# Prologue rebuilt: loads by need on two queues, side work off VectorE, the first v with an fp32 bias row, dummy matmuls between the layers of the position network

## What was changed

- Loads: SyncE's loads are cut and put in another order (constants of the position network first, `out_b`, the head masks and most of `w_slot` later); x, `w_vu`, a new row `row_v` and `out_b` go out from ScalarE's queue.
- Off VectorE: the splitting of the bias rows, `dft_lo` and `dq_blocks` to GpSimd; `pbd`, `dqT`, `dA`, `dc`, `dcs` and two of the four spectra copies to ScalarE; `slot_b` and `values_w` into step 2 of the pipeline, still on VectorE. GpSimd's `vu_lo` moves from ahead of the first `vs_lo` to behind it.
- The first v takes its bias from one fp32 row by a matmul with one row of ones, where it took three bf16 rows that had been through a scratch tensor in HBM.
- TensorE: 30 matmuls of ones (128x128, bf16) at the start, 3 after each pair of transposes, 6 after the first layer's matmuls; nothing reads their result. The pieces of the first v run behind the matmuls of layers 1 and 2 (numbered from 0), in groups of 3 and 4; the `d_Wq` product comes behind layer 2, and the `d_WkT` products ahead of the spectra.

The core of the diff:

```diff
+WARM_START, WARM_TURN, WARM_LAYER = 30, 3, 6
...
-A_BANKS = (2, 3, 5, 0)
+A_BANKS = (2, 3, 4, 0)
...
+            first_pos = pos_at["out_b"].start
+            first_slot = slot_at["d_Wv"].start
+            sp.dma_start(pos_sb[:, 0:first_pos], w_pos[:, 0:first_pos]).then_inc(l_pos, 16)
+            sp.dma_start(const_sb[:, 0:P], w_const[:, 0:P]).then_inc(l_const, 16)
             sp.dma_start(lin_sb[:, :], w_lin).then_inc(l_lin, 16)
-            sp.dma_start(xT_sb[:, 0, :], xT[0]).then_inc(l_xT[0], 16)
-            sp.dma_start(vu_sb, w_vu).then_inc(l_vw, 16)
-            sp.dma_start(xT_sb[:, 1, :], xT[1]).then_inc(l_xT[1], 16)
+            sp.dma_start(dft_f_sb[:, :, :], dft_f).then_inc(l_f, 16)
+            sp.dma_start(slot_sb[:, 0:first_slot], w_slot[:, 0:first_slot]).then_inc(l_query, 16)
+            sp.dma_start(const_sb[:, P:], w_const[:, P:]).then_inc(l_masks, 16)
             sp.dma_start(dft_t_sb[:, :, :, :], dft_t).then_inc(l_t, 16)
-            sp.dma_start(slot_sb[:, :], w_slot).then_inc(l_slot, 16)
-
             sp.wait_ge(s_rows, 1)
             sp.dma_start(row_out.rearrange("a (p k) -> p a k", p=P), row_split[:, :, :]).then_inc(st_rows, 16)
+            sp.dma_start(main_sb[:, :], w_main).then_inc(l_main, 16)
+            sp.dma_start(dft_i_sb[:, :, :, :], dft_i).then_inc(l_i, 16)
+            sp.dma_start(slot_sb[:, first_slot:], w_slot[:, first_slot:]).then_inc(l_slot, 16)
             sp.wait_ge(st_rows, 16)
             sp.wait_ge(s_zero, 1)
             sp.dma_start(row_parts[0:3, :], row_out).then_inc(l_rows, 16)
...
+            def warm(n):
+
+                for _ in range(n):
+                    mm(bank[3][:, 0:P], ones_bf[:, :], ones_bf[:, :], start=True, stop=True)
...
                     if piece is None:
-                        pe.wait_ge(l_rows, 16)
-                        pe.wait_ge(s_ones, 1)
+                        pe.wait_ge(l_row_v, 16)
+                        pe.wait_ge(e_zero, 1)
                         for h in range(2):
-                            mm(bank[h][:, 0:CH], ones_bf[:, :], row_parts[:, ROW_V:ROW_V + CH],
-                               start=False, stop=True).then_inc(s_vps, 1)
+                            mm(bank[h][:, 0:CH], ones_f[0:1, :], row_v_sb, start=False, stop=True).then_inc(s_vps, 1)
                         continue
...
+            pe.wait_ge(s_ones, 1)
+            warm(WARM_START)
             pe.wait_ge(l_const, 16)
-            pe.wait_ge(l_lin, 16)
             for layer in range(4):
                 pe.wait_ge(s_pact, layer + 1)
                 for c in range(2):
                     nc.tensor.transpose(bank[7][0:R, c * P:(c + 1) * P], pact[:, c, :], ident).then_inc(s_ptr, 1)
-                if layer >= 1:
-                    first_v(1)
+                if layer == 0:
+                    pe.wait_ge(l_lin, 16)
+                warm(WARM_TURN)
                 pe.wait_ge(s_pactT, layer + 1)
                 w = lin_sb[:, layer * R:(layer + 1) * R] if layer < 3 else lin_sb[:, 3 * R:3 * R + CH]
                 for c in range(2):
                     o = bank[5 + c][:, 0:R] if layer < 3 else bank[5 + c][:, 0:CH]
                     mm(o, pactT[:, c, :], w, start=True, stop=True).then_inc(s_plin, 1)
-                if layer >= 1:
-                    first_v(2)
-
-            pe.wait_ge(l_slot, 16)
-            mm(bank[4][:, 0:S], slot("d_Wq"), slot("slotT"), start=True, stop=True).then_inc(s_dq, 1)
+                if layer == 0:
+                    warm(WARM_LAYER)
+                if layer == 1:
+                    first_v(3)
+                if layer == 2:
+                    pe.wait_ge(l_query, 16)
+                    mm(bank[4][:, 0:S], slot("d_Wq"), slot("slotT"), start=True, stop=True).then_inc(s_dq, 1)
+                    first_v(4)
+
+            pe.wait_ge(s_dqb, 1)
+            blocks = dq_blocks[:, :, :].rearrange("p h s -> p (h s)")
+            mm(bank[4][:, 0:HS], slot("d_WkT"), blocks, start=True, stop=True)
+            for c in range(2):
+                last = mm(bank[4][:, HS + c:HS + c + 1], blocks[:, c * P:(c + 1) * P], slot("d_bk"),
+                          start=True, stop=True)
+            last.then_inc(s_dA, 1)
 
             pe.wait_ge(s_coef, 1)
             pe.wait_ge(l_t, 16)
             pe.wait_ge(s_v, 1)
             for part in range(2):
                 for q in range(NQ):
+                    if part == 1 and q == 0:
+                        pe.wait_ge(s_prep, 1)
                     o = bank[A_BANKS[2 * part + q]][:, 0:CH]
                     mm(o, dft_t_sb[:, 0, part, q * P:(q + 1) * P], coef[:, 0, :], start=True, stop=False)
                     if part == 0 and q == 0:
                         pe.wait_ge(s_coef, 2)
                     mm(o, dft_t_sb[:, 1, part, q * P:(q + 1) * P], coef[:, 1, :], start=False,
                        stop=True).then_inc(s_Aps, 1)
...
+            act.dma_start(xT_sb[:, 0, :], xT[0]).then_inc(l_xT[0], 16)
+            act.dma_start(vu_sb, w_vu).then_inc(l_vw, 16)
+            act.dma_start(row_v_sb, row_v).then_inc(l_row_v, 16)
+            act.dma_start(xT_sb[:, 1, :], xT[1]).then_inc(l_xT[1], 16)
+            act.dma_start(pos("out_b"), w_pos[:, pos_at["out_b"]]).then_inc(l_out_b, 16)
             act.wait_ge(l_vw, 16)
             nc.scalar.activation(vu_hi[:, :], vu_sb, ACT.Copy).then_inc(s_whi, 1)
             leading(0, 0)
             leading(0, 1)
+            act.wait_ge(l_f, 16)
+            nc.scalar.activation(dft_hi[:, :, :], dft_f_sb, ACT.Copy).then_inc(s_dft_hi, 1)
+            act.wait_ge(l_pos, 16)
+            act.wait_ge(l_out_b, 16)
+            for c in range(2):
+                nc.scalar.activation(pbd[:, c, :], pos("out_b"), ACT.Copy,
+                                     scale=pos("decay")[:, c:c + 1]).then_inc(s_pbd, 1)
+            act.wait_ge(s_dq, 1)
+            nc.scalar.activation(dqT[:, :], bank[4][:, 0:S], ACT.Identity, bias=slot("d_bq")).then_inc(s_dqT, 1)
             v_of(0, 0)
+            act.wait_ge(s_dA, 1)
+            nc.scalar.activation(dA[:, :], bank[4][:, 0:HS], ACT.Copy)
+            nc.scalar.activation(dcs[:, :], bank[4][:, HS:HS + 2], ACT.Copy, scale=SCALE)
+            nc.scalar.activation(dc[:, :], bank[4][:, HS:HS + 2], ACT.Copy).then_inc(s_prep, 1)
...
+            for n in (1, 3):
+                act.wait_ge(s_Aps, n + 1)
+                nc.scalar.activation((A_r, A_i)[n // 2][:, n % 2, :], bank[A_BANKS[n]][:, 0:CH],
+                                     ACT.Copy).then_inc(s_Aact, 1)
...
-            for layer in range(4):
+            def root(layer):
+
                 pool.wait_ge(s_pms, layer + 1)
                 tt(pss2[:, :], pss[:, :], plus_half[:, :], ALU.pow).then_inc(s_prms, 1)
 
-            pool.wait_ge(s_whi, 1)
-            tt(vu_lo[:, :], vu_sb, vu_hi[:, :], ALU.subtract).then_inc(s_wlo, 1)
+            root(0)
+            whole = pos("rows")
+            nc.gpsimd.tensor_copy(row_split[:, 0, :], whole).then_inc(s_split, 1)
+            pool.wait_ge(s_split, 1)
+            tt(row_res[:, 0, :], whole, row_split[:, 0, :], ALU.subtract).then_inc(s_split, 1)
+            pool.wait_ge(s_split, 2)
+            nc.gpsimd.tensor_copy(row_split[:, 1, :], row_res[:, 0, :]).then_inc(s_split, 1)
+            pool.wait_ge(s_split, 3)
+            tt(row_res[:, 1, :], row_res[:, 0, :], row_split[:, 1, :], ALU.subtract).then_inc(s_split, 1)
+            pool.wait_ge(s_split, 4)
+            nc.gpsimd.tensor_copy(row_split[:, 2, :], row_res[:, 1, :]).then_inc(s_rows, 1)
+            root(1)
+            pool.wait_ge(s_dft_hi, 1)
+            tt(dft_lo[:, :, :], dft_f_sb, dft_hi[:, :, :], ALU.subtract).then_inc(s_dft_lo, 1)
+            root(2)
+            root(3)
+            pool.wait_ge(l_masks, 16)
+            pool.wait_ge(s_dqT, 1)
+            tt(dq_blocks[:, :, :], dqT[:, :].unsqueeze(1).to_broadcast([P, H, S]),
+               const("headmask").rearrange("p (h s) -> p h s", h=H), ALU.mult).then_inc(s_dqb, 1)
 
             def trailing_sum(j, p):
 
@@ -1048,6 +1100,8 @@
                 tt(vs_lo[:, :], vs_sb[:, p, :], vs_hi[:, :], ALU.subtract).then_inc(s_sumlo, 1)
 
             trailing_sum(0, 0)
+            pool.wait_ge(s_whi, 1)
+            tt(vu_lo[:, :], vu_sb, vu_hi[:, :], ALU.subtract).then_inc(s_wlo, 1)
...
-                if layer == 0:
-                    split_rows()
-                if layer == 1:
-                    for c in range(2):
-                        ts(pbd[:, c, :], pos("out_b"), pos("decay")[:, c:c + 1], None, ALU.mult)
                 if layer == 3:
                     link(tt(prd[:, :], prec[:, :], pos("decay"), ALU.mult))
                 for c in range(2):
@@ -1202,39 +1242,30 @@
                         if c == 1:
                             link(last)
                     else:
+                        dve.wait_ge(s_pbd, 2)
                         stt(coef[:, c, :], bank[5 + c][:, 0:CH], prd[:, c:c + 1], pbd[:, c, :], ALU.mult,
```

(113 more changed lines are left out.)

## What the kernel has to compute

```python
def attn(x):                                         # x: 16 x 256 x 128
    u = silu(x @ u_w + u_b)                          # 384 wide
    v = silu(x @ v_w + v_b)                          # 8 heads of 48
    h_ = pos_idx @ pos_w + pos_b                     # position network, 256 x 64
    for w, bb in ((lw0, lb0), (lw1, lb1), (lw2, lb2)):
        h_ = relu(_srms(h_)) @ w + bb                # _srms: x / (rms + 1e-8)
    coefs = relu(_srms(h_)) @ out_w + out_b          # 256 x 384
    a = concatenate([zero, pos * decay, zero])       # decay = 0.99 ** position
    tv = irfft(rfft(a, 512) * rfft(v, 512))[:256]    # a Toeplitz product along the sequence
    return (u * tv) @ o_w + o_b
x = layernorm(x + attn(x))
# then: 16 slots attend to x, one gated expert network for each slot, x attends to the slots
x = layernorm(x + ffn(x))
```

## The kernel as it stood

| | |
|---|---|
| time, median of 3 | 312.06 us |
| profiled execution: its time, its span | 311.81 us, 310.0 us |
| mean granted TensorE clock | 0.974 |
| busy: PE, DVE, ACT, POOL | 280.9, 242.1, 160.9, 170.7 us |
| first spectra matmul, first forward transform (starts) | 20.20 us, 27.89 us |
| DMA over the span | 30.66 MB, 99 GB/s |

### Profiler output for the unedited kernel

The page is one execution under the profiler, slowest core; times in us unless marked ns, Lnnn a source line. Parts: engine busy times, 40 slices in busy tenths (PEclk is TensorE's granted clock), DMA queues, the critical chain, the costliest instruction groups (busy, mean ns, idle before and its releaser), DMA issues. The chain is left out here.

```text
span 310.0 us, 6908 instructions
## 1 busy us (share of the span) xinstructions
PE 280.9 (91%) x2062; PEld 239.3 (77%) x2062; DVE 242.1 (78%) x616; ACT 160.9 (52%) x382; POOL 170.7 (55%) x228
## 2 busy tenths in 40 slices
PE   1899899999999999999999879999989779989981
PEld 0757799999999999999998768885736458777761
DVE  3786899999999999999998556764464567999971
ACT  2220446545565654555555467672467324676763
POOL 2131688888888988888898420000100433767683
PEclk9999999999999999999999999999999857999998
DMA  7456014343344343334332004542000001222231
GB/s 247 152 184 227 2 34 139 135 121 99 124 152 152 122 149 86 117 135 152 135 118 68 20 24 138 193 137 70 0 2 2 0 0 35 85 79 78 87 104 51
DMA packets 18939, 30.66 MB, mean 99 GB/s; under 512 B 2467, under 2 KB 14886, under 8 KB 18918
## 3 DMA queue, kind: packets, MB, share of 16 engines
q1 hardware_dynamic: 18918, 30.40, 30.4%
HBM read 26.19 MB, written 4.20 MB: 98 GB/s over the span
## 5 line engine op out<-in xcount | busy, mean ns | idle before, releaser
L1078 POOL TENSOR_TENSOR shared<-shared 128x768 f32<-128x768 f32 x16 | 29.4, 1840 | 11.0 <-DVE shared L1302 10.8
L1302 DVE TENSOR_TENSOR shared<-psum,A_i 128x384 f32<-128x384 f32 x64 | 32.5, 549 | 3.0 <-PE psum L555 2.4
L1072 POOL TENSOR_TENSOR shared<-shared 128x768 f32<-128x768 f32 x16 | 29.5, 1844 | 6.6 <-DVE shared L1261 5.8
L1302 DVE TENSOR_TENSOR shared<-psum,A_r 128x384 f32<-128x384 f32 x64 | 31.2, 549 | 0.3
L1080 POOL TENSOR_TENSOR shared<-shared 128x768 f32<-128x768 f32 x16 | 29.1, 1821 | 0.2
L619 PE MATMUL psum<-dft_i_sb,shared 128*128 128x128 f32 x192 | 25.4, 282 | 1.9 <-ACT shared L921 1.3
L1108 POOL TENSOR_TENSOR shared<-shared,crec 128x512 f32<-128x512 f32 x16 | 16.9, 1058 | 18.1 <-DVE crec L1450 18.1
L608 PE MATMUL psum<-main_sb,shared 128*128 128x128 f32 x192 | 25.8, 279 | 1.1 <-POOL shared L1072 1.1
L619 PEld LDWEIGHTS psum<-dft_i_sb,shared 128*128 128x128 f32 x192 | 22.6, 191 | 3.7 <-issue 2.4
L608 PEld LDWEIGHTS psum<-main_sb,shared 128*128 128x128 f32 x192 | 24.0, 191 | 1.7 <-POOL shared L1072 1.5
L921 ACT ACTIVATE shared<-psum,main_sb 128x256 f32<-128x256 f32 x48 | 19.2, 472 | 10.5 <-PE psum L597 10.5
(11 more groups left out here) (204 smaller groups left out, 803.0 us busy)
## 6 DMA issues: line engine op xcount, KB each, us to landing
exp_sb<-experts SPq DMA_DIRECT2D x16, 768.0 KB, 4.3
xT_sb<-xT SPq DMA_DIRECT2D x16, 128.0 KB, 2.2
x_sb<-x SPq DMA_DIRECT2D x16, 128.0 KB, 2.1
x_scratch<-x_sb SPq DMA_DIRECT2D x16, 128.0 KB, 1.7
tokens_in<-x_scratch SPq DMA_DIRECT2D x16, 128.0 KB, 2.0
x_sb<-x_scratch SPq DMA_DIRECT2D x16, 128.0 KB, 2.0
out<-shared SPq DMA_DIRECT2D x16, 128.0 KB, 1.7
shared<-bias SPq DMA_DIRECT2D x4, 256.0 KB, 2.6
```

The lines of the kernel that those rows point to most:

```text
L1072: tt(g_sb[:, :, :, :].rearrange("p c h n -> p c (h n)"), y_sb[:, :, :, :].rearrange("p c h n -> p c (h n)"), u_sb[:, pb, :, :], ALU.mult). ...
L1078: tt(Y_r[:, :, :], rr[:, :, :], ii[:, :, :], ALU.subtract).then_inc(s_Y, 1)
L1302: last = tt(o[:, q, :], bank[b + q][:, 0:CH], a[:, q, :], ALU.mult)
```

## Forecast, written ahead of the run

One serial chain up to the first forward transform (27.89 us) was taken to set the time: 2.0 + 0.8 + 1.4 + 2.5 - 1.2 = 5.5 us, less some 0.4 and about 0.2, predicting 307.1 us, range 304.6 to 309.8.

## Measured

Run time went up by 0.96%.

The changed kernel takes 314.89 us, the median of 4 runs (314.82 to 315.35), beside 312.05 us of the kernel before (311.71 to 312.14). The ratio is 1.0096, with a 95% interval of 1.0079 to 1.0114: slower by some 2.9 us, where a gain of 5 us was forecast.

A forecast was written before the change was run, and what follows sets the result against it.

The forecast's parts named there:

- TensorE's low clock in the prologue costs time, though the granted clock reads 1.00: Prologue: the same pair of 384-column matmuls takes 1.63 us, later 0.81; read as 1.2 GHz giving way to 2.4 GHz.
- The dummy matmuls bring the rise of the clock forward, so that layers, last matmuls and spectra run at the high level: Prologue: 2.4 GHz comes only after long busy time on TensorE; dummies should bring it forward, gaining 0.8, 1.4 and 2.5 us.
- The last layer's matmuls, 2.92 us, become 1.5: Last layer of the position network: its matmuls fall from 2.92 to about 1.5 us, a gain of 1.4 us.
- Two layers gain 0.8 us: Position network: a layer takes 3.12 us, about 0.4 less each at the double clock, 0.8 us in two layers.
- The forecast had allowed 0.2 us: Position network: GpSimd's added work between the roots may delay VectorE a little, costing about 0.2 us more.
- The v pieces and the fp32 row cost 1.2 us on the chain: Between layers 2 and 3: first v's last pieces and fp32 bias row, about 2.2 us of TensorE, some 1.2 on the chain.
- The way to no gain that the prediction called strongest: Layers: too few dummies, clock stays low, v pieces and row cost 4 us; about 312.8 us; same 0.04, slower 0.04 overall.
- The smaller loads bring layer 1 forward by 2.0 us: Start: first transposes near 4.2 instead of 6.11 us; without row splitting, layer 1 begins near 6.9 instead of 8.87, gaining 2.0.
- The spectra gain 2.5 us: Spectra before the first forward transform: 7.69 us become 5.2, sixteen instructions at 0.32 us, slot products ahead; gain 2.5 us.
- What is won or lost in the prologue is carried to the end: From the first forward transform TensorE is full and VectorE nearly so; an earlier start is carried to the end almost whole.
- the 0.4 us counted for the small copies in step 2: Pipeline step 2: small VectorE copies moved there, where VectorE has little slack, give back some 0.4 us.

## Looking back

### Why the prediction was wrong

The main cause of the measured 2.9 us is the fp32 bias row of the first v. It puts 2.92 us of TensorE work, at the engine's low level of 1.2 GHz, where the bf16 row took 0.85 us, and in the changed prologue TensorE has almost no idle time to take it: 0.26 us between 13.44 us, where layer 2's matmuls start, and the first forward transform at 31.08. With the row left out the kernel took 312.63 us, with the first v and its row as before 311.87 us, against 314.89 with the change; the kernel before took 311.92 beside those two and 312.05 beside the change. With the row moved behind the last layer's matmuls it still took 315.52 us (kernel before: 311.51): it is the work, not its place. What is left above the kernel before without the row, 0.7 us, is not clear of noise (ratio 1.0014, 0.9988 to 1.0039).

The gain that should have outweighed the row depended on TensorE's high clock, and the change did not bring that where it counted: with the row as before and enough dummies the kernel took 306.72 us, beside 311.51. The fp32 row together with that many dummies was not run. An estimate from the rows: four fp32 instructions of 384 columns took 1.55 us at the high level and the bf16 row 0.49, so it would be about 1.1 us more, some 307.8 us, inside the range that was forecast.

- **TensorE's low clock in the prologue costs time, though the granted clock reads 1.00: right.** With the first v put back the last layer's matmuls took 2.92 us under a recorded granted clock of 0.50; with more dummies they took 1.55 under 1.00. The kernel before has them at 2.92 too.
- **The dummy matmuls bring the rise of the clock forward, so that layers, last matmuls and spectra run at the high level: this is the step that failed.** With 30 at the start, 3 and 6 in the gaps the low level was in force until about 27 us in the profiled execution, later than the 24 us of before, and without any dummies the time was the same (ratio 1.0093 against 1.0096). The missing part was holding the clock more than raising it: in two other profiled executions with the same 30, 3 and 6 it did rise among the first 30 (the transposes behind them took 0.38 us instead of 0.64) and was lost by about 8 us. With 64 at the start it was lost between 13 and 14.5 us, still before the last layer; with 64, then 8 behind each pair of transposes and 10 more behind the matmuls of layers 1 and 2, it stayed. The Trainium skill, page "TensorE: Matmul & The Clock Gate", section "What's actually happening", says that "the default state is throttled, and activity releases the throttle"; the traces here agree, with 0.50 and 1.00. A sum that gives every matmul its price at the high level is right only if the high level is sure.
- **The last layer's matmuls, 2.92 us, become 1.5: no gain, 2.93 us.** With the high clock they measured 1.55.
- **Two layers gain 0.8 us: they lost 0.4.** TensorE's part kept its length, and in layer 1 VectorE's step behind the root took 1.22 us instead of 0.17, ending with GpSimd's `dft_lo`, 1.26 us, beside it. The kernel before shows the same in its last layer, 1.64 us, where GpSimd made `vu_lo`, 1.80 us. The Trainium skill, page "SBUF — State Buffer", section "SBUF: two separate sides", tells of a port pair that VectorE and GpSimd share, and that one of them holds for its whole instruction when VectorE's runs in a two-port mode or reads two inputs from SBUF; these durations agree with that, but no trace shows the mode. No run took this overlap away, so its price at the end is not shown. The forecast had allowed 0.2 us.
- **The v pieces and the fp32 row cost 1.2 us on the chain: 3.85 us.** They had been priced at the high clock, 2.2 us of work with 1.0 of it hidden; it was 4.9 us, from 14.48 to 19.34 us with the `d_Wq` product. The way to no gain that the prediction called strongest named just this mechanism, the low clock and the row at double price, at 312.8 us; the time came out 2.1 us above that.
- **The smaller loads bring layer 1 forward by 2.0 us: 0.63.** `w_lin` was still what the first layer waited for last. It is issued third on SyncE's queue at 1.66 us as before, and now shares the transfers with x and `w_vu` (384 KB) from ScalarE's queue; TensorE waited for it till 6.34 us, before till 6.11. The 0.63 us is 0.44 from transposes that no longer wait for `w_lin` (the matmuls behind them start at 6.78 instead of 7.22 us) and 0.19 from the row splitting that left VectorE. Between 6.34 and 6.78 us stand three dummies, whose place is behind the wait for `w_lin`: they lie on the chain. Without dummies the matmuls started when `w_lin` had landed, at 6.57 us.
- **The spectra gain 2.5 us: 1.74 us, of which 1.28 were only moved** ahead of them with the `d_WkT` products. With the high clock the spectra took 4.95 us, near the 5.2 that had been counted.
- **What is won or lost in the prologue is carried to the end: right.** The span behind the first forward transform was 282.1 us before, 281.8 after, and between 281.1 and 282.2 in the six other kernels. That also leaves nothing for the 0.4 us counted for the small copies in step 2.

### What to carry to other kernels

Price work on TensorE at the clock that its stage really has: compare the durations of equal instructions across the trace, here 1.63 and 0.81 us for the same pair. Dummy matmuls pay if the clock rises and is held until the real work is dense: here a few of them did nothing, and enough of them, in every layer, turned a ratio of 0.999 into 0.985, some 4.5 us. Dummies that stand behind a wait on the chain are themselves on the chain. A one-row fp32 matmul took as long as one with 64 rows and the same columns, 2.92 us for two of them: adding a bias that way can cost more than the detour it saves.

### What the runs showed of the hardware

- The granted clock read 1.00 throughout the first 28 us of the kernel before and of the changed one, while their matmuls had the durations that other runs show under a recorded 0.50 (2.92 us for the same four instructions). It reads 0.50 in the prologue only in the three profiled executions in which the clock had risen early and fallen again. A 1.00 ahead of the first recorded change is no evidence of the high level. The Trainium skill, page "TensorE: Matmul & The Clock Gate", section "Seeing it yourself", warns that these records can't be fully trusted; this case agrees.
- The moment of the rise differs between executions of nearly the same program: about 24 us before, 27 us with the change, 29.5 us without dummies, 25 us with the first v put back. It moves the time by itself: without dummies the spectra began 0.2 us earlier than with them (24.93 against 25.13 us), and the first forward transform 1.2 us later (32.28 against 31.08).
- Whether 30 dummies of 128 columns at the start raise the clock differs as well: the transposes behind them took 0.64 us in the changed kernel and 0.38 us in two others whose TensorE program is the same up to there.
- A tiny VectorE instruction (128x2) took 1.22 us beside a GpSimd subtraction of 1.26 us, and 1.64 us beside one of 1.80 us, against 0.15 to 0.17 us alone.
